# Causal masks on TensorE: float32r identity and mask in place of bfloat16 ones

## What was changed

The mask and the identity become float32r tiles, and the transposed mask goes away: in "second" products the mask tile is the stationary operand and the identity the moving one, which gives its transpose. The input of masks is one 128 x 128 matrix, VectorE makes three set-up copies in place of four (the semaphore s_set counts to 5 in place of 6), and the expert bias is loaded once for each token row and broadcast where it was loaded four times over.

```diff
--- before.py
+++ after.py
@@ -388,11 +388,10 @@
         mx = sb("max", [P, 2, NT, 2 * PAIRS * SUB])
         mhl = sb("neg_max", [2 * PAIRS * SUB, 2, P], F32R)
         ident = sb("ident", [P, P])
-        masks_stage = stage[:, 0, 0:2 * P].rearrange("p (m n) -> p m n", m=2)
+        masks_stage = stage[:, 0, 0:P]
         spread_stage = stage[0:PARTS * HG, 0, 2 * P:3 * P]
-        identb = sb("ident_bf", [P, P], BF16)
-        mask = sb("mask", [P, P], BF16)
-        maskT = sb("maskT", [P, P], BF16)
+        identr = sb("ident_r", [P, P], F32R)
+        mask = sb("mask", [P, P], F32R)
         spread = sb("spread", [PARTS * HG, P], BF16)
         on = sb("attn_raw", [P, 2, TILE])
         sums = sb("sums", [P, 2, SPAN])
@@ -401,7 +400,7 @@
         invh = sb("inverse_by_head", [PARTS * HG, TILE], BF16)
         one = sb("one", [P, 1])
         exponent = sb("minus_half", [P, 1])
-        eb = sb("bias_expert", [P, SUB, NE])
+        eb = sb("bias_expert", [P, NE])
 
         per = SUB * NE
         router = xn[:].rearrange("p s d -> p (s d)")
@@ -498,7 +497,7 @@
                 sp.dma_start(ident[:], ident_in).then_inc(s_id, 16)
                 sp.dma_start(x[:, 1], x_in[TILE:2 * TILE, :].rearrange("(s p) d -> p s d", p=P)).then_inc(s_x[1], 16)
                 sp.dma_start(place_stage, place_in.rearrange("p a m -> p (a m)")).then_inc(s_place, 16)
-                sp.dma_start(eb[:].rearrange("p s e -> p (s e)"), ebias_in).then_inc(s_eb, 16)
+                sp.dma_start(eb[:], ebias_in).then_inc(s_eb, 16)
                 sp.wait_ge(s_w1l, 1)
                 sp.dma_start(masks_stage, masks_in).then_inc(s_mask, 16)
                 sp.dma_start(spread_stage, spread_in).then_inc(s_mask, 16)
@@ -570,7 +569,7 @@
                         if n == 2:
 
 
-                            sp.wait_ge(s_set, 6)
+                            sp.wait_ge(s_set, 5)
                             load_expert(0)
                             sp.wait_ge(s_w2l, 2)
                             load_expert(1)
@@ -711,8 +710,7 @@
                 split_x(0)
                 dve.wait_ge(s_mask, 32)
                 dve.wait_ge(s_id, 16)
-                for dst, src in ((mask, masks_stage[:, 0]), (maskT, masks_stage[:, 1]), (identb, ident[:]),
-                                 (spread, spread_stage)):
+                for dst, src in ((mask, masks_stage), (identr, ident[:]), (spread, spread_stage)):
                     dve.tensor_copy(dst[:], src).then_inc(s_set, 1)
                 split_qk(0, ps[:, 2])
                 split_qk(1, ps[:, 3])
@@ -815,7 +813,7 @@
 
                     dve.wait_ge(s_rtT, t + 1)
                     done(dve.tensor_scalar(sc, tanh, 0.5, 0.5, ALU.mult, ALU.add))
-                    done(dve.tensor_tensor(sel, sc, eb[:], ALU.add))
+                    done(dve.tensor_tensor(sel, sc, eb[:].rearrange("p (o e) -> p o e", o=1).broadcast_to((P, SUB, NE)), ALU.add))
                     for s in range(SUB):
                         last = dve.max(top[:, s], sel[:, s])
                     done(last)
@@ -1077,7 +1075,7 @@
                         o = heads(step, pars, 0, wide)[:, i]
                         last = pe.matmul(o, lhs(par), rhs(par), start=True, stop=mask_at is None)
                         if mask_at is not None:
-                            last = pe.matmul(o[:, mask_at:mask_at + P], identb[:], m[:], start=False, stop=True)
+                            last = pe.matmul(o[:, mask_at:mask_at + P], m[0][:], m[1][:], start=False, stop=True)
                     return last
 
                 def banks_free(uses):
@@ -1126,7 +1124,7 @@
                         last.then_inc(s_rtT, 1)
 
 
-                pe.wait_ge(s_set, 6)
+                pe.wait_ge(s_set, 5)
                 pe.wait_ge(s_pa, NT * PLACES // 2)
                 pe.wait_ge(s_pd, NT * PLACES // 2)
                 for step in ATTENTION:
@@ -1147,7 +1145,7 @@
                         block_i = slice((i - qh * SUB) * P, (i - qh * SUB + 1) * P)
                         scores(step, pars, lambda par: qs[:, qh, a, block_i],
                                lambda par: ks[:, 2 * a + par, part * TILE:part * TILE + wide], wide,
-                               w - P if part == qh else None, mask).then_inc(s_f, 1)
+                               w - P if part == qh else None, (identr, mask)).then_inc(s_f, 1)
                     if step.kind == "second":
                         n, j, pr, pars = step.args
                         g, qh = HALVES[n]
@@ -1157,7 +1155,8 @@
                         wide = max(w, LEAST)
                         a = g * PAIRS + pr
                         scores(step, pars, lambda par: ks[:, 2 * a + par, j * P:(j + 1) * P],
-                               lambda par: qs[:, qh, a, TILE - wide:], wide, wide - w if j >= qh * SUB else None, maskT
+                               lambda par: qs[:, qh, a, TILE - wide:], wide, wide - w if j >= qh * SUB else None,
+                               (mask, identr)
                                ).then_inc(s_s, 1)
                     if step.kind == "values":
                         n, j = step.args
@@ -1263,11 +1262,10 @@
     arrays = {
         "x": x[0], "w1": apart(w1), "b1c": np.concatenate([b1[:2 * D].reshape(4, P).T, ones], axis=1), "b1v": rows(b1[2 * D:]),
         "w2": apart(w2.reshape(H * SLOT, D)),
-        "gate": apart(np.asarray(L0_ffn_gate_w).T), "ebias": rows(np.tile(np.asarray(L0_ffn_expert_bias), SUB)),
+        "gate": apart(np.asarray(L0_ffn_gate_w).T), "ebias": rows(L0_ffn_expert_bias),
         "w": np.concatenate([shared[None], routed]),
         "ident": np.eye(P, dtype=np.float32),
-        "masks": np.stack([np.where(i[None, :] > i[:, None], MASK, 0.0), np.where(i[None, :] < i[:, None], MASK, 0.0)],
-                          axis=1).astype(np.float32),
+        "masks": np.where(i[None, :] > i[:, None], MASK, 0.0).astype(np.float32),
         "spread": np.tile(np.repeat(np.eye(HG, dtype=np.float32), SLOT, axis=1), (PARTS, 1)),
         "place": to,
     }
```

## The program it belongs to

```python
def _L0_attn_ref(x, W1, b1, W2, b2):
    y = jnp.einsum('bse,ef->bsf', x, W1) + b1
    ...
    q, k, v = jnp.split(y, 3, axis=-1)              # 16 heads of 16 features
    w = jnp.einsum('bhqd,bhkd->bhqk', q, k) / dk
    mask = jnp.tril(jnp.ones((S, S), dtype=x.dtype))
    w = w * mask - NEG_BIG * (1.0 - mask)
    w = jax.nn.softmax(w, axis=-1)
    attn = jnp.einsum('bhqk,bhkd->bhqd', w, v)
    ...
x = x + _layernorm(_L0_attn_ref(_layernorm(x), W1, b1, W2, b2))
# a shared expert and 16 routed ones, the 8 best of them by sigmoid(gate) + bias
x = x + _layernorm(_L0_ffn_ref(_layernorm(x), ...))
```

## The kernel as it stood

| what | before |
| --- | --- |
| median of 3 runs | 549.33 us |
| profiled execution, span of its slowest core | 548.5 us (cores 544.3 to 548.5) |
| TensorE products / weight loads, busy | 496.3 us (90%) / 375.3 us (68%) |
| VectorE / ScalarE / GpSimd, busy | 357.1 / 201.7 / 176.2 us |
| mask products (L1080) | 256 of 230 ns median, from 42.5 to 235.7 us |
| chain that ended last | TensorE 79%, VectorE 8%, DMA 6%, ScalarE 2% |

### One profiled run, no edit

How to read it: one execution, slowest core, us unless ns; L and a number is a source line. 1 busy time by engine, 2 the same in 40 slices (tenths; PEclk the granted TensorE clock), 3 DMA queues, 4 the chain that set the end, 5 groups by cost and what they waited for, 6 DMA issues and landing times.

```text
span 548.5 us, 7805 instructions; the slowest of 8 cores (544.3 to 548.5 us)
## 1 busy us (share of the span) xinstructions
PE 496.3 (90%) x2940; PEld 375.3 (68%) x2940; DVE 357.1 (65%) x715; ACT 201.7 (37%) x365; POOL 176.2 (32%) x199
## 2 busy tenths in 40 slices
PE   0589993999999989999999999999999999999992
PEld 0367652455554744469878888888888888888882
DVE  0656982448997594436758756667666576675666
ACT  2542130755456267842423222222222223222223
POOL 1898000111311141221403883255522455310002
PEclk9989996999999999999999999999999999999996
DMA  7037895300200010300000221111011110000002
GB/s 176 13 77 134 226 123 59 119 3 4 60 4 3 2 43 19 117 3 1 2 0 2 77 97 59 57 59 44 14 59 59 59 59 0 1 2 0 1 0 76
DMA packets 13916, 26.22 MB, mean 48 GB/s; under 512 B 5388, under 2 KB 8088, under 8 KB 13880
## 3 DMA queue, kind: packets, MB, share of 16 engines
q1 hardware_dynamic: 13192, 24.74, 18.2%
q10 hardware_dynamic: 432, 0.92, 0.7%
q0 software_dynamic: 256, 0.08, 0.3%
HBM read 21.23 MB, written 4.19 MB: 46 GB/s over the span
## 4 chain that ended last, share of the span: by engine, by line
PE 79%; DVE 8%; DMA 6%; ACT 2%; issue 2%; SPq 2%; POOL 1%; ACTq 0%; POOLq 0%
PE banks L274 55%; PE banks L1078 12%; PE banks L1174 6%; DMA k_stack<-qk_scratch 4%; PE banks L1080 2%; DMA x<-in_x 2%; DVE max L855 2%; PE banks L1056 1%; SPq L531 1%; PE banks L1028 1%; DVE probs L801 1%; ACT probs L987 1%; ACT normed L317 1%; DVE norm_x_stats L746 0%; SPq L565 0%
## 5 line engine op out<-in xcount | busy, mean ns | idle before, releaser
L274 PE MATMUL banks<-xT_hi,k_stack 128*128 128x512 f32 x544 | 176.6, 396 | 1.0 <-issue 0.8
L855 DVE TENSOR_REDUCE max<-banks 128x1 f32<-128x512 f32 (+3 forms) x160 | 93.8, 627 | 41.9 <-PE banks L1080 30.9
L274 PEld LDWEIGHTS banks<-xT_hi,k_stack 128*128 128x128 f32 x544 | 102.3, 188 | 24.7 <-issue 1.7
L987 ACT ACTIVATE probs<-banks 128x512 f32<-128x512 f32 (+2 forms) x160 | 82.5, 559 | 88.0 <-PE banks L1080 73.0
L274 PE MATMUL banks<-xT_lo,k_stack 128*128 128x512 f32 x272 | 107.5, 395 | 0.0
L274 PEld LDWEIGHTS banks<-k_stack 128*128 128x128 f32 x816 | 101.9, 190 | 4.3 <-DVE k_stack L785 0.9
L274 PE MATMUL banks<-k_stack 128*128 128x256 f32 x816 | 103.2, 283 | 0.7 <-DVE k_stack L785 0.7
L1009 ACT ACTIVATE probs<-banks 128x512 f32<-128x512 f32 x68 | 40.6, 599 | 162.4 <-PE banks L274 162.3
L779 DVE SCALAR_TENSOR_TENSOR probs<-probs,banks 128x512 f32<-128x512 f32 x68 | 46.7, 686 | 82.0 <-ACT probs L1009 81.9
L644 POOL TENSOR_TENSOR k_stack<-w_stage,one 128x512 fp32r<-128x512 f32 x39 | 44.7, 1147 | 114.1 <-PE banks L274 114.1
L1078 PE MATMUL banks<-k_stack,q_stack 128*128 128x512 f32 (+2 forms) x192 | 70.1, 414 | 11.1 <-DMA k_stack<-qk_scratch 9.0
(11 more groups left out here) (118 smaller groups left out, 437.1 us busy)
## 6 DMA issues: line engine op xcount, KB each, us to landing
w_stage<-in_w SPq DMA_DIRECT2D x17, 768.0 KB, 4.2
q_stack<-qk_scratch SPq DMA_DIRECT2D x12, 128.0 KB, 6.8
k_stack<-qk_scratch SPq DMA_DIRECT2D x6, 256.0 KB, 17.2
x<-in_x SPq DMA_DIRECT2D x2, 512.0 KB, 12.0
qk_scratch<-qk_hi SPq DMA_DIRECT2D x4, 256.0 KB, 6.9
qk_scratch<-qk_lo SPq DMA_DIRECT2D x4, 256.0 KB, 7.0
out<-x SPq DMA_DIRECT2D x4, 256.0 KB, 2.2
w_stage<-in_w ACTq DMA_DIRECT2D x1, 768.0 KB, 8.0
```

The source lines that it names most:

```text
L274: last = pe.matmul(out, a(c), b(c), start=(c == 0 and n == 0), stop=(c == chunks - 1 and n == 2))
L855: dve.tensor_reduce(m[:, par[0]:par[-1] + 1, pr, i % SUB], heads(step, par, 0, seen(n, i, part)), AX.X, ALU.max).then_inc(s_mx, 1)
L987: act.activation(pt[:, key % PROBS, 2 * pr + par[0]:2 * pr + par[-1] + 1, 0:w], heads(step, par, wide - w, wide), ACT.Exp, scale=float(DH) ...
```

## Measured

The edit saved 0.53% of the run time.

The changed kernel takes 546.61 us, the median of 4 runs (546.26 to 547.12), against 549.13 us for the kernel before on the same chip: a ratio of 0.9947, 95% interval 0.9931 to 0.9962. It is 2.5 us faster. All times here are of executions in which neither die ran at a lower clock than usual.

What follows compares the result with a forecast made beforehand. TensorE was taken to set the pace from 110 to 236 us; 172 x 0.09 = 15.5 us plus 2 to 4 us from 84 early masks, about 17 us in all, gave 565 us, between 549 and 571.

Steps and rivals of the forecast that it cites:

- a float32r product of 128 columns runs at float32's rate, 0.20 us: Attention's mask products: two records of 128 columns at 0.79 ns a column, so mask plus product becomes about 0.33 us.
- The term of +0.09 us a mask: Added time for each mask plus product; 172 masks from 110 to 236 us give 15.5 us.
- The opposite outcome: Masks: float32r streams as fast as bfloat16, longer load hides behind score product; about 549.5 us; within 0.2%: chance 0.20.
- the mask's price in bfloat16, 0.114 us: Attention's masked 256 column products: 0.24 us from mask to mask, against 0.126 us for the product without a mask.
- added work on TensorE reaches the time: Attention: nearly whole for 172 masks from 110 to 236 us; a quarter to a half of 84 earlier, 2 to 4 us.
- the dropped copy and the smaller transfers bring next to nothing: Set-up: one VectorE copy, half the mask's transfer, three quarters of the bias's; small, all before the masks are needed.

## Afterwards

### Why the prediction was wrong

The main cause of the measured outcome, 546.61 us against 549.13 (2.5 us faster, ratio 0.9947), is the type of the mask products: they are float32r now like the score products around them, and by the records their weights are loaded under the score product ahead. With bfloat16 masks the load began only with the mask's own product (49.56 and 49.56 us); with float32r it begins 0.22 us ahead of it (50.97 for 51.19 us), and the distance from mask to mask falls from 0.36 to 0.34 us over 512 columns and from 0.24 to 0.23 over 256. With only the type changed in the kernel before, it took 547.05 us (ratio 0.9951, interval 0.9935 to 0.9968); the whole change took 546.61 (interval 0.9931 to 0.9962); with everything of the change but the type it took 549.81 (1.0002, 0.9981 to 1.0022).

- **That a float32r product of 128 columns runs at float32's rate, 0.20 us, was the step that failed.** It stood on durations of plain float32 products (0.79 ns a column, recorded twice), which are another kind, and on the code's habit of widening its float32r products to 256 columns, which is no measurement. The product behind a float32r mask starts 0.06 us after it, and the mask is recorded at 222 ns against 230 for bfloat16. With each float32r mask issued twice, the second added 0.114 to 0.123 us (569.65 us in all), less than the 0.20 us that the step wanted and more than its 128 columns (53 ns at 2.4 GHz); the limit there is taken to be its weight load. The Trainium skill, "TensorE: Matmul & The Clock Gate", section "LDWEIGHTS (loading the stationary operand)", gives columns / 1.2 ns for a load, 107 ns at 128 columns. The 114 to 123 ns come close to that, though a single float32r load is recorded at 197 ns and a bfloat16 one at 98. The term of +0.09 us a mask, 15.5 us over 172 of them, was in truth about -0.011 us a mask over all 256. The trace of before held float32r rows of its own, the experts' products at 256 columns (283 ns) and at 512 (count, busy us, mean ns, idle before):

```profile
L274 PE MATMUL banks<-xT_hi,k_stack 128*128 128x512 f32 x544 | 176.6, 396 | 1.0 <-issue 0.8 <-DVE probs L781 0.2
```

These give (396 - 283) / 256 = 0.44 ns a column and, by estimate, 283 - 128 x 0.44 = 227 ns at 128 columns, where 222 was measured. That the rate would hold below 256 columns no row of before could show, but this was a price to set beside float32's. The prediction's own terms also add up to 17.4 to 19.3 us, 567 to 569 us, and not to its 565; the slip is small beside the miss.

- **The opposite outcome was seen, but as a tie.** The prediction named as its strongest way to fail that the columns stream as fast as bfloat16's and the longer load hides behind the score product, which is what happened. It left the time at 549.5 us, as it left out that the bfloat16 load did not hide there. The trace of before showed that: 14.1 and 13.0 us of idle time ahead of the mask loads, 14.2 us of them put down to issue, and every mask load at the start of its product. The Trainium skill, "TensorE: Matmul & The Clock Gate", section "Architectural detail: the array is 16× 32×32, not 1× 128×128", says that TensorE's queue can pull weight loads ahead of products in flight. The float32r mask loads of this trace start up to 0.22 us ahead, in agreement; the bfloat16 mask loads behind a float32r product do not. It is not bfloat16 as such: with every bfloat16 mask issued twice, the second load starts 0.05 us ahead of its product, and the second mask added only 0.055 to 0.060 us. Nor is it any change of type: in the kernel before, float32r loads behind bfloat16 masks start 0.03 us ahead, and a plain float32 load of 16 columns behind a float32r product 0.23 us ahead. Why the load is held back in the one order, and whether by its type or by its faster way of loading (98 ns against 197), no run shows.

- **That the mask's price in bfloat16, 0.114 us, comes partly from the next product's weight load sticking out agrees with the records.** It still sticks out: the product behind a float32r mask starts 0.06 us after it and is recorded at 0.33 us, where one of 256 columns without a mask ahead takes 0.28, so 0.11 us in all, about one weight load. With bfloat16 it is 0.04 and 0.08 us (0.36 for 0.28), 0.12 in all. That fits a gain of 0.01 to 0.02 us a mask and not more.

- **That added work on TensorE reaches the time came out right in sum, in part by luck.** The prediction let nearly all of it through from 110 to 236 us (172 masks) and a quarter to a half of it earlier (84 masks), 0.75 to 0.84 over all 256. With every mask issued twice, 0.76 of the added length reached the time in float32r (569.65 us) and 0.77 in bfloat16 (561.15 us), one run each. But by the traces the last 160 masks let 0.80 and 0.87 of it through, less than nearly all, and the first 96 let 0.69 and 0.51 through, above the quarter to a half that was said; the two errors offset each other. For removed work it holds less: without any mask the kernel took 535.68 us, 10.9 less and not 28. VectorE was then as busy as TensorE (44.5 and 44.2 of 50 us), the waits for exponentials grew from 1.5 to 5.5 us, and a lower clock took a part as well (0.77 against 0.88 from 65 to 90 us); what share each has is open.

- **That the dropped copy and the smaller transfers bring next to nothing was right**: 549.81 against 549.92 us with them alone.

### What to carry to other kernels

A short product of another type between float32r products is judged by where its weight load starts: if the record of the load starts with its own product although the product ahead is long enough, it isn't hidden, and giving the short product its neighbours' type may hide it even where the load gets twice as long. Price a product in a type and width that no row shows from rows of its own type at other widths, or by running it alone, or give both prices an even chance; a rate taken from another type, or a habit of the code, is no price. What an added cost gives in time need not come back when the same cost is taken away. A share that fits over the whole kernel can still be wrong in each of its parts.

### What the runs showed of the hardware that was not expected

- A bfloat16 weight load behind a float32r product starts only with its own product, while float32r mask loads there start 0.11 to 0.24 us ahead. A bfloat16 load behind a bfloat16 product starts ahead too (0.05 us), a float32r load behind a bfloat16 one as well (0.03 us), and so does a plain float32 load of 16 columns behind a float32r product (0.23 us). The price here is 0.01 to 0.02 us a mask.
- A float32r product of 128 columns is recorded at 222 ns, a bfloat16 one at 230, and the next product starts within 0.06 us. Back to back a second one adds 0.114 to 0.123 us, about one weight load, against 0.055 to 0.060 for bfloat16.
- Masks in two halves of 64 stationary columns made a round of product and mask 0.61 us long where it was 0.36, with 512 columns between. The Trainium skill, "TensorEngine Tiling (Array Packing)", section "Key Properties", says that changing the tiling mode drains TensorE. The 0.43 us from the start of a 512 column product to the halves, where the whole mask of bfloat16 came after 0.32, is in line with it; the drain itself no run measures.
